# A two-layer graph network: layer two's dense work is spread over all edges, and layer one takes one product per pair from ScalarE

**Trace summary.** One profiled execution on the slowest core, in us unless ns is written; L12 is line 12 of the kernel. 1 busy time (PEld: TensorE's weight loads), 2 busy tenths in 40 slices (PEclk: granted clock), 3 DMA queues, 4 the chain that ended last, 5 costly groups with the idle time before them and its releaser, 6 DMA issues.

```text
span 1368.4 us, 33598 instructions
## 1 busy us (share of the span) xinstructions
PE 1112.7 (81%) x7262; PEld 982.4 (72%) x7262; DVE 1079.1 (79%) x3661; ACT 840.2 (61%) x2494; POOL 1006.3 (74%) x801
## 2 busy tenths in 40 slices
PE   3789999999999999977799999999999999300000
PEld 3778988988988988866689889898888888200000
DVE  3657777777777769943388888888799999996886
ACT  1356666666666665533366666666566666596888
POOL 5877777788888888887777777788888888886000
PEclk9899999999999999989999999999999999655555
DMA  6885544466666663569854444466663447799996
GB/s 162 278 269 191 171 146 156 142 137 134 126 128 140 128 124 35 83 136 275 284 183 153 146 154 147 142 129 139 121 153 35 54 54 192 199 351 360 423 421 278
DMA packets 123759, 242.16 MB, mean 177 GB/s; under 512 B 18610, under 2 KB 76592, under 8 KB 123056
## 3 DMA queue, kind: packets, MB, share of 16 engines
q1 hardware_dynamic: 48368, 180.69, 35.7%
q0 software_dynamic: 69856, 57.85, 28.9%
q10 hardware_dynamic: 5488, 3.15, 0.8%
HBM read 137.06 MB, written 104.56 MB: 177 GB/s over the span
## 4 chain that ended last, share of the span: by engine, by line
PE 56%; DMA 16%; POOL 15%; issue 6%; ACT 2%; SPq 2%; DVE 2%; POOLq 0%; ACTq 0%; DVEq 0%
POOL nodes L495 15%; PE ps_y L1045 10%; PE ps_b L1142 9%; PE ps_b L1143 9%; PE ps_b L1146 9%; DMA nodes<-store,put_i 6%; PE ps_x L1034 5%; PE ps_m L1180 4%; PE ps_m L1179 4%; DMA store<-nodes 4%; DMA xin<-nodes 3%; PE ps_g L1163 2%; PE ps_g L1168 2%; ACT store L1011 2%; DMA out_rows<-store 1%
## 5 line engine op out<-in xcount | busy, mean ns | idle before, releaser
L495 POOL DMA_INDIRECT nodes<-store,put_i x392 | 617.8, 1576 | 119.4 <-issue 99.3
L670 DVE SCALAR_TENSOR_TENSOR msg<-ps_b,coef_now,msg 128x128 f32<-128x128 f32 x1960 | 541.1, 343 | 126.7 <-ACT share L938 121.9
L938 ACT ACTIVATE share<-ps_b,coef_now 128x128 f32<-128x128 f32 x784 | 245.5, 364 | 366.9 <-PE ps_b L1146 358.8
L1142 PE MATMUL ps_b<-basis_hi,gT_hi 128*128 128x512 f32 x784 | 341.7, 436 | 2.1 <-ACT gT_hi L861 2.1
L1143 PE MATMUL ps_b<-basis_lo,gT_hi 128*128 128x512 f32 x784 | 308.2, 393 | 0.0
L522 POOL DMA_INDIRECT store<-in_x,src_i x196 | 195.8, 999 | 66.8 <-issue 59.4
L1146 PE MATMUL ps_b<-basis_hi,gT_lo 128*128 128x512 f32 x784 | 243.1, 391 | 0.0
L522 POOL DMA_INDIRECT store<-nodes,src_i x196 | 187.7, 957 | 63.1 <-issue 63.1
L1045 PE MATMUL ps_y<-loop_w,xT 128*128 128x128 f32 x1560 | 216.3, 283 | 12.1 <-DVE yout L727 9.0
L1045 PEld LDWEIGHTS ps_y<-loop_w,xT 128*128 128x128 f32 x1560 | 196.7, 198 | 19.7 <-issue 17.0
L1146 PEld LDWEIGHTS ps_b<-basis_hi,gT_lo 128*128 128x128 f32 x784 | 147.6, 188 | 33.4
(11 more groups left out here) (96 smaller groups left out, 1256.8 us busy)
## 6 DMA issues: line engine op xcount, KB each, us to landing
nodes<-yout SPq DMA_DIRECT2D x96, 512.0 KB
store<-in_x SPq DMA_DIRECT2D x39, 640.0 KB, 17.0
store<-nodes SPq DMA_DIRECT2D x39, 640.0 KB, 16.9
out_rows<-store SPq DMA_DIRECT2D x39, 640.0 KB, 17.3
xin<-nodes SPq DMA_DIRECT2D x48, 512.0 KB
xin<-in_x SPq DMA_DIRECT2D x47, 512.0 KB
nodes<-store,put_i POOLq DMA_INDIRECT x392, 3.4
store<-same_d POOLq DMA_DIRECT2D x5, 1152.0 KB, 8.2
```

Of the source, the lines that this page charges most:

```text
L495: pool.indirect_dma_start(out=nodes[l][:, :], out_offset=bass.IndirectOffsetOnAxis(ap=put_i[:, c:c + 1], axis=0), in_=sums[:, c, :], in_of ...
L670: i = nc.vector.scalar_tensor_tensor(out=o, in0=y, scalar=cf, in1=sofar, op0=ALU.mult, op1=ALU.add)
L938: i = nc.scalar.activation(share[:, s, half, j, :], ps_b[half][:, j, NB // 2 - 1, :], ACT.Copy, scale=coef_now[:, s, j * NB + b:j * NB + b ...
L1142: nc.tensor.matmul(o[j], gT_hi[:, s, j, :], hi, start=True, stop=False)
```

**Starting point.**

- time, median of 3 (lowest to highest): 1366.63 us (1366.32 to 1370.05)
- profiled execution: its time, its span: 1370.17 us, 1368.4 us
- TensorE matmul busy: 1112.7 us, 81%
- VectorE / ScalarE busy: 1079.1 us, 79% / 840.2 us, 61%
- GpSimd busy: 1006.3 us, 74%
- scatter-adds, line 495: x392, 617.8 us busy, mean 1576 ns
- gathers, line 522, both layers: x392, 383.5 us busy
- HBM read / written: 137.06 MB / 104.56 MB

**Reference program.**

```
W    = einsum('rb,bio->rio', w_comp, basis)
agg  = segment_sum(h[src], dst * 16 + rel)            # (node, relation) sums
out  = relu(einsum('nri,rio->no', agg, W) + h @ loop_w + bias)     # one layer, done twice
x    = layernorm(x + layer2(layer1(x)))
```

**Modification.** In layer two twelve turns (it was ten) stand ahead of the edges. The other twelve are spread over 96 of the 98 pairs: one half-block with every second pair. In layer one, the 80 pairs that carry half-blocks give ScalarE one share in place of two: VectorE does the fourth product of the second half too (14 scale-and-add instructions a pair instead of 12), and TensorE transposes the sum by one transpose in place of two fp32 products. Pairs without dense work in layer one, and all of layer two, keep two shares.

```diff
-DFIRST = (4, 10)
+DFIRST = (4, 12)
 MIXED = tuple(DTURNS - d for d in DFIRST)
+SPAN = (4, 8)
+MIXP = tuple(n * m for n, m in zip(SPAN, MIXED))
+ONE = MIXP[0]
...
+        def dense_of(l, q, n):
+            every = SPAN[l] // 4
+            return (q + DFIRST[l], n // every) if n % every == 0 else None
...
-            def messages(s, k, half):
+            def messages(s, k, half, two):
...
-                wait(dve, shared, k * 2 + (half + 1))
-                for b in range(half * NB // 2, (half + 1) * NB // 2 - 1):
+                    wait(dve, shared[0], k + 1)
+                elif two:
+                    wait(dve, shared[1], k + (1 - ONE))
+                given = half == 0 or two
+                for b in range(half * NB // 2, (half + 1) * NB // 2 - given):
...
                 def mixed(q, first=False):                      # VectorE; ScalarE and TensorE alike
-                    for i in range(4):
-                        step_m(q * 2 + i // 2, i % 2, True, not first or i > 0, not first or i > 1,
-                               (q + DFIRST[l], i) if l else None)
+                    for n in range(SPAN[l]):
+                        step_m(q * (SPAN[l] // 2) + n // 2, n % 2, True, not first or n > 0, not first or n > 1,
+                               dense_of(l, q, n) if l else None, l > 0)
...
-                with dve.Fori(2 * MIXED[l], TURNS) as it:
-                    for u in range(G):
-                        step_m(it, u, True, True, True)
+                for u in range(G):
+                    step_m(MIXP[l] // 2, u, True, True, True, None, l > 0 or u > 0)
+                if MIXP[l] // 2 + 1 < TURNS:
+                    with dve.Fori(MIXP[l] // 2 + 1, TURNS) as it:
+                        for u in range(G):
+                            step_m(it, u, True, True, True)
...
-                    if b_:                                      # ScalarE
+                    if b_ and two:
                         make_shares((u + 1) % 2, k - 1, 1)
...
                         for j in range(2):                      # TensorE
-                            nc.tensor.matmul(ps_m[:, j, :], msg[:, s, j, :], ident[:, :], start=True, stop=False)
-                            i = nc.tensor.matmul(ps_m[:, j, :], share[:, s, 1, j, :], ident[:, :],
-                                                 start=False, stop=True)
+                            if two:
+                                nc.tensor.matmul(ps_m[:, j, :], msg[:, s, j, :], ident[:, :], start=True, stop=False)
+                                i = nc.tensor.matmul(ps_m[:, j, :], share[:, s, 1, j, :], ident[:, :],
+                                                     start=False, stop=True)
+                            else:
+                                i = nc.tensor.transpose(ps_m[:, j, :], msg[:, s, j, :], ident[:, :])
```

More of the change, by code:

```diff
@@ L215, in build_rgcn @@
         gt_rest = sem("gt_rest")
-        shared = sem("shared")
+        shared = [sem(f"shared{h}") for h in range(2)]
         based = sem("based")
@@ L671, in messages @@
                                                            op0=ALU.mult, op1=ALU.add)
-                        i.then_inc(linked, 2 if b % (NB // 2) == NB // 2 - 2 else 1)
+                        i.then_inc(linked, 2 if given and b % (NB // 2) == NB // 2 - 2 else 1)
             def scan(c, s, k, first):
@@ L739, in dense_half, with step_m @@
                         move_y(t * 4 + (H + i - 1), j // 2, j % 2 * Q)
-                def step_m(it, u, a_, m_, c_, dense=None, l=l, K=K):
+                def step_m(it, u, a_, m_, c_, dense=None, two=True, l=l, K=K):
                     if m_:
-                        messages((u + 1) % 2, it * G + (K + u - 1), 0)
+                        messages((u + 1) % 2, it * G + (K + u - 1), 0, two)
                     if a_:
@@ L749, in step_m @@
                     if m_:
-                        messages((u + 1) % 2, it * G + (K + u - 1), 1)
+                        messages((u + 1) % 2, it * G + (K + u - 1), 1, two)
                     if c_:
@@ L770, in _ @@
                     dve.wait_ge(same_in[1], 2 * 16)
-                with dve.Fori(1, 5) as q:
-                    mixed(q)
-                if l == 0:
+                    with dve.Fori(1, 5) as q:
+                        mixed(q)
                     dve.wait_ge(same_in[2], 3 * 16)
-                with dve.Fori(5, MIXED[l]) as q:
+                with dve.Fori(1 if l else 5, MIXED[l]) as q:
                     mixed(q)
@@ L900, in dense_half, with step_m @@
                         move_y(h - 1, j // 2, j % 2 * Q)
-                def step_m(q, i, next_, a_, d_, dense=None, b_=True, l=l, K=K, H=H):
+                def step_m(q, i, next_, a_, d_, dense=None, b_=True, two=True, l=l, K=K, H=H):
                     u = i % 2
@@ L939, in make_shares @@
                                                  scale=coef_now[:, s, j * NB + b:j * NB + b + 1])
-                    i.then_inc(shared, 1)
+                    i.then_inc(shared[half], 1)
                 if l:
@@ L949, in mixed @@
                 def mixed(q, first=False):
-                    for i in range(4):
-                        step_m(q, i, True, True, not first, (q + DFIRST[l], i), not first or i > 0)
+                    for n in range(SPAN[l]):
+                        step_m(q * (SPAN[l] // 4) + n // 4, n % 4, True, True, not first or n > 3, dense_of(l, q, n),
+                               not first or n > 0, l > 0)
                 if l == 0:
@@ L988, in _ @@
                     move_y(h + 1, 0, Q, TAILQ - Q, TAIL)
-                with act.Fori(MIXED[l], PAIRS // 4) as q:
+                if MIXP[l] // 4 < PAIRS // 4:
                     for i in range(4):
-                        step_m(q, i, True, True, True)
+                        step_m(MIXP[l] // 4, i, True, True, True, None, True, l > 0 or i > 0)
+                    with act.Fori(MIXP[l] // 4 + 1, PAIRS // 4) as q:
+                        for i in range(4):
+                            step_m(q, i, True, True, True)
                 for i in range(2):
@@ L1135, in times_bases @@
                     wait(pe, linked, k * 16 - (8 if half == 0 else 0))
-                    wait(pe, shared, k * 2 + (half - 1))
                     w = NB // 2 * D
@@ L1147, in times_bases, with step_m @@
                     i.then_inc(based, 1)
-                def step_m(it, u, a_, b_, c_, d_, dense=None, l=l, K=K, H=H):
+                def step_m(it, u, a_, b_, c_, d_, dense=None, two=True, l=l, K=K, H=H):
                     k = it * G + (K + u)
@@ L1175, in step_m @@
                         wait(pe, linked, k * 16 - 16)
-                        wait(pe, shared, k * 2 - 2)
                         wait(pe, scanned, k - 2)
                         for j in range(2):
-                            nc.tensor.matmul(ps_m[:, j, :], msg[:, s, j, :], ident[:, :], start=True, stop=False)
-                            i = nc.tensor.matmul(ps_m[:, j, :], share[:, s, 1, j, :], ident[:, :],
-                                                 start=False, stop=True)
+                            if two:
[4 more added lines that the diff above has]
+                                i = nc.tensor.transpose(ps_m[:, j, :], msg[:, s, j, :], ident[:, :])
                         i.then_inc(msg_t, 1)
@@ L1193, in mixed @@
                 def mixed(q, first=False):
-                    for i in range(4):
-                        step_m(q * 2 + i // 2, i % 2, True, not first or i > 0, not first or i > 1, not first,
-                               (q + DFIRST[l], i))
+                    for n in range(SPAN[l]):
+                        step_m(q * (SPAN[l] // 2) + n // 2, n % 2, True, not first or n > 0, not first or n > 1,
+                               not first or n > 3, dense_of(l, q, n), l > 0)
                 mixed(0, True)
@@ L1207, in _ @@
                 node_mm(l, h + 1, 1, TAILQ - Q, TAIL)
-                with pe.Fori(2 * MIXED[l], TURNS) as it:
-                    for u in range(G):
-                        step_m(it, u, True, True, True, True)
+                for u in range(G):
+                    step_m(MIXP[l] // 2, u, True, True, True, True, None, l > 0)
+                if MIXP[l] // 2 + 1 < TURNS:
+                    with pe.Fori(MIXP[l] // 2 + 1, TURNS) as it:
+                        for u in range(G):
+                            step_m(it, u, True, True, True, True)
                 for m in range(LAG):
```

**Forecast.** VectorE bounds layer one, imperfect overlap layer two's edges (698 to 1155 us), DMA engines the layer norm: from 1143 us, 111 us up to 1254 us plus 126 us give 1380 us, 1378 us with edges ending earlier; range 1362 to 1392.

**After the run.** Change in run time: +1.2%.

| | before | after |
|---|---|---|
| time, median of four (lowest to highest) | 1367.68 us (1366.32 to 1370.05) | 1385.38 us (1383.36 to 1385.88) |
| ratio, 95% interval | | 1.0125 [1.0106, 1.0144] |
| span of the profiled execution | 1368.4 us | 1384.0 us |
| last scan of layer one | 592.2 us | 540.3 us |
| SyncE issues layer two's basis load | 551.4 us | 553.5 us |

The change makes the kernel 1.25% slower. The table lists starts of instructions, read from the two traces. Layer one gains 52 us. 33 us of it reach layer two's dense work, which now waits for the loads that SyncE issues from 553.5 us on and no longer for the end of layer one; 16 us reach the first scan, since two more turns stand ahead. Then the edges of layer two take 21.7 us more, and the layer norm 9.8 us more.

What follows compares the result with a forecast made beforehand.

Steps and rivals of the forecast that it cites:

- 4.65 us for a pair of layer two: Layer two's edges: 4.5 us mean at best, 4.65 us with imperfect overlap, so 98 pairs end near 1155 us.
- the prediction's own two prices: Layer two's edges before the change: 56 pairs at 5.4 us with dense work and 42 bare pairs at 4.24 us.
- Layer one: Layer one's changed pairs: 4.9 us each, bound by VectorE, so 80 pairs save 40 us.
- The release of layer two's dense work: Layer two's basis load waits for GpSimd's 164th scatter near 580 us; dense turns start some 10 us earlier, not 40.
- Two more turns: Dense turns ahead of layer two's edges: two more cost 18 us, so the edges start about 8 us later.
- The layer norm's loads: Layer norm: dense blocks hold SyncE, prefetch starts near 1143 us; 77 MB take 111 us at 265 GB/s, then 126 us.

**Why the prediction was right, and which of its terms were not.**

The prediction was a slower kernel, 1378 us, because layer one's gain would be mostly lost and the layer norm would start its loads late. The kernel took 1385.38 us. The direction was right and the time was in the range, but the main cause of the loss was not in the prediction. That the number came so close is in part luck. Layer two's edges took some 44 us longer than foreseen (500 us and not 456); but they also began some 24 us sooner (16 us earlier than before and not 8 us later), and the layer norm lost some 15 us less (10 us and not 25).

**The main cause.** The part in layer two costs more than the part in layer one brings: alone they gave 1405.35 us and 1343.55 us against 1368.37 us. In layer two's part the largest cost is VectorE's loop. Its body grew from four pairs to eight (from 163 to 315 instructions, register and semaphore instructions included), and each of the ten jumps back then stopped VectorE for 2.4 to 2.7 us and 0.6 to 0.95 us more a few instructions later: 32 us. At each of them VectorE's sequencer ran nothing for 2.7 to 3.0 us behind the branch. With that loop written out and all else as in the change, the waits vanished, the last scan came 29.5 us earlier and the kernel took 1363.97 us instead of 1385.38. With only the long loop put into the kernel before, five such waits appeared and the time rose from 1367.88 to 1380.91 us. The instruction queue moved more too: 35 packets between 700 and 980 us, 6 before. The Trainium skill (Runtime: NRT & Kernel Launch, Instruction fetch mechanics) has the rule: "A taken branch whose target isn't in the current 2-page window forces a DMA fetch of the target page before execution can continue". The trace agrees in that packets of instructions came at the jumps and the sequencer stood; whether the target lay outside of such a window is not seen in any run.

**The step that failed: 4.65 us for a pair of layer two.** The prediction took the mean of the two kinds of pair, 4.5 us at best, and "with imperfect overlap 4.65 us", so 456 us for the 98 pairs. The first and last scan are 500.4 us apart; 97 steps of 4.65 us would be 451 us. Two thirds of this miss are the jumps, which were not in the sum: `SPAN` of 8 doubles the loop body, and it was read as a schedule, not as code length. The other third, 17 us, is that the two kinds do not overlap. With the loop written out it is 4.82 us a pair (468.0 us, 97 steps), and TensorE has no gap (279.88 of 280 us): a bare pair takes it 4.17 us, and a half-block adds 1.25 us to the pair that carries it. The mean of the prediction's own two prices, 48 pairs at 5.4 us and 50 at 4.24, is already 4.8 us and not 4.5. The 4.5 comes out if TensorE's time is shared out by the number of its instructions, 30 in the mean against 36; but a bare pair's 24 take 4.17 us and the half-block's 12 take 1.25. TensorE's row of the kernel before, 150.00 of 150 us busy in the bare pairs, had shown that it had nothing to give there. A matmul's end is modelled, so the rows alone do not prove a full TensorE; that 98 pairs and 48 half-blocks at these prices make 469 us does bear it out.

**Layer one.** The prediction put a changed pair at 4.9 us, bound by VectorE, and the gain at 40 us. The kind was right, and the price a little too high. Between 110 and 440 us the changed kernel does 276 products of line 1158, four a pair, so 4.78 us a pair; VectorE is busy 419 us of the 430 from 90 to 520 us. The gain is 52 us.

**The release of layer two's dense work: a second wrong term.** The prediction estimated that GpSimd's 164th scatter holds the basis load until some 580 us, so that only 10 us of layer one's gain would come through. It was issued at 553.5 us, and the trace of the kernel before already had it at 551.4 us. There the dense work waited for the end of layer one (its last scan starts at 592.2 us), not for this load. So 33 us came through. The edges began 16 us earlier, and not 8 us later. This error hid part of the first one.

**Two more turns.** Priced at 18 us; from the first dense transpose to the first scan it is 120.8 us against 103.7 us, so 17.1 us. Right.

**The layer norm's loads.** That SyncE issues its DMAs in order, so that nine x blocks stand behind the dense blocks, was right: they are issued at 1165.4 us, right behind the last dense store. With eight of them moved between the dense blocks the kernel took 1374.88 us, so this costs 10.5 us. The length of the layer norm from the first of these loads was put too high: 237 us were expected, 219 us were measured. Beside the scatters the kernel moved 355 GB/s in all from 1165 to 1254 us, where the prediction had reckoned with 265 GB/s net of the scatters, taken from a stretch in which the kernel before moved 295 in all.

**What is left of the change's idea.** With the loop written out and the x blocks early the changed kernel took 1349.57 us, still above the 1343.55 us of layer one's part alone. Its edges are 7.4 us shorter, but they carry 48 half-blocks and not 56, and eight of them at 1.25 us are 10 us: by these prices the spreading itself has shortened nothing. The two more turns ahead made the first scan 15.6 us later. A turn ahead of the edges costs some 8.6 us (17.1 us for two), and its four half-blocks among the edges cost 5 us.

**What to carry to other kernels.**

Count the instructions of a loop body as a cost of its own: to unroll a schedule into a longer body may cost a few microseconds at each jump back on the engine that has no slack. Equal gaps one loop turn apart, at the first instruction of the body, show it. The releaser that a profile names for such a gap is a guess; check whether that engine had long been done, and when the sequencer's next instruction came behind the branch. Before mixing two kinds of work to make them overlap, price each on the engine that shows no gap: if it shows none in either kind, the mean of the two is all that mixing gives. When one queue issues all DMAs in program order, work that is spread later in time takes every load behind it along, prefetches of the next stage too.

**What was not expected of the hardware.**

A jump back cost VectorE 2.4 to 3.4 us with bodies of 315 and 325 instructions (register and semaphore instructions included), and nothing that the profile shows as a wait with bodies of up to 163: in layer one of the changed kernel, with a body of 158, VectorE waits 0.2 us in all between 110 and 440 us. TensorE's loop over the same eight pairs is no shorter (240 products and 316 weight loads, register and other instructions in a turn of the trace) and shows no gap at its own jump back: it goes from one pair's last product at 1115.99 us to the next at 1116.13 us. Why VectorE's loop is loaded anew at every turn and TensorE's stands without a gap, at which length between 163 and 315 it begins, and whether the place of the loop in the program matters, was not tried.
